# Far loads at the beginning of an even step, and the stores of a block's x on ScalarE's own DMA queue

## The diff under test

In an even step SyncE issues the six far loads right behind part 0, not behind part 1. SyncE issues no stores any more: ScalarE issues the two stores of a block's x on its own DMA queue, one rounding after the copy to `turned_x`. ScalarE's step takes the slot (0 to 3) in place of the half, so its loop holds four blocks.

```diff
--- before.py
+++ after.py
@@ -223,12 +223,6 @@
             sp.dma_start(wt3_sb[:, :], wt3).then_inc(top_loaded, 16)
 
 
-            def store_x(t, slot):
-                wait(sp, x_copied, t + 1)
-                for copy in range(2):
-                    dst = bass.AP(scratch, (2 * slot + copy) * F * N, [[P, P], [1, P]])
-                    sp.dma_start(dst, turned_x[:, slot % 2, :]).then_inc(x_stored, 16)
-
             def load_features(slot, part):
                 lo, hi = LOADS[part]
                 par = slot % 2
@@ -252,30 +246,25 @@
                         sp.dma_start(far_x[Q * r:Q * r + Q, half, :], src).then_inc(far_loaded, 16)
 
             for t in range(2):
-                store_x(t, t)
                 sp.wait_ge(x_stored, 32 * (t + 1))
                 for part in range(len(LOADS)):
                     load_features(t, part)
             load_far(0)
-            store_x(2, 2)
-            sp.wait_ge(x_stored, 96)
-            store_x(3, 3)
             sp.wait_ge(base_ready, 1)
 
             def step(t, s):
-
 
 
                 wait(sp, x_stored, 32 * min(t + 4, T) if known(t) else 32 * (t + 4))
                 load_features((s + 2) % 4, 0)
+                if s % 2 == 0:
+                    if known(t) and t == 0:
+                        sp.wait_ge(far_made, 2)
+                    load_far((s + 2) % 4)
                 wait_product(sp, t, 4)
                 load_features((s + 2) % 4, 1)
-                if s % 2 == 0:
-                    load_far((s + 2) % 4)
                 wait_product(sp, t, 5)
                 load_features((s + 2) % 4, 2)
-                if not (known(t) and t >= T - 4):
-                    store_x(t + 4, s)
                 wait_product(sp, t, 6)
                 load_features((s + 2) % 4, 3)
                 wait_product(sp, t, 7)
@@ -385,7 +374,8 @@
                 src = bass.AP(emb, (t & (2 * BPG - 1)) * ND, [[F * 2 * D, P], [2 * D, F], [1, ND]])
                 nc.scalar.activation(stage[:, par, :, :], src, ACT.Copy).then_inc(staged, 1)
 
-            def copy_x(t, par):
+            def copy_x(t, slot):
+                par = slot % 2
                 wait(act, x_turned, t + 1)
                 wait(act, x_stored, 32 * (t - 1))
                 if not (known(t) and t < 4):
@@ -395,6 +385,14 @@
                     if par == 0:
                         wait(act, far_loaded, FAR_LOADED // 2 * (t - 2))
                 nc.scalar.activation(turned_x[:, par, :], turn_x, ACT.Copy).then_inc(x_copied, 1)
+
+            def store_x(t, slot):
+
+                wait(act, x_copied, t + 1)
+                wait(act, x_stored, 32 * t)
+                for copy in range(2):
+                    dst = bass.AP(scratch, (2 * slot + copy) * F * N, [[P, P], [1, P]])
+                    nc.scalar.dma_start(dst, turned_x[:, slot % 2, :]).then_inc(x_stored, 16)
 
             def copy_base(t, par):
 
@@ -446,18 +444,23 @@
             stage_block(0, 0)
             stage_block(1, 1)
             copy_x(0, 0)
+            store_x(0, 0)
             copy_x(1, 1)
+            store_x(1, 1)
             stage_block(2, 0)
             stage_block(3, 1)
-            copy_x(2, 0)
-            copy_x(3, 1)
+            copy_x(2, 2)
+            store_x(2, 2)
+            copy_x(3, 3)
+            store_x(3, 3)
             stage_block(4, 0)
             copy_base(0, 0)
             round_far(0)
             relu0(0)
             copy_base(1, 1)
 
-            def step(t, par):
+            def step(t, s):
+                par = s % 2
                 relu0_swapped(t, 0)
                 relu0_swapped(t, 1)
                 round_pair(t, 0)
@@ -472,21 +475,23 @@
                 round_pair(t, 3)
                 round_pair(t, 4)
                 if not (known(t) and t >= T - 4):
-                    copy_x(t + 4, par)
+                    copy_x(t + 4, s)
                 round_pair(t, 5)
+                if not (known(t) and t >= T - 4):
+                    store_x(t + 4, s)
                 if not (known(t) and t == T - 1):
                     relu0(t + 1)
                 round_pair(t, 6)
                 if not (known(t) and t >= T - 2):
                     copy_base(t + 2, par)
 
-            step(0, 0)
-            step(1, 1)
-            with act.Fori(1, T // 2 - 3) as pair:
-                step(pair * 2, 0)
-                step(pair * 2 + 1, 1)
-            for t in range(T - 6, T):
-                step(t, t % 2)
+            for t in range(4):
+                step(t, t)
+            with act.Fori(1, T // 4 - 2) as four:
+                for s in range(4):
+                    step(four * 4 + s, s)
+            for t in range(T - 8, T):
+                step(t, t % 4)
 
             act.wait_ge(top_loaded, 16 * 7)
             act.wait_ge(split_used, NSP * T)
```

## What the kernel has to compute

```python
e = jnp.stack([tbl_0[ids[:, 0]], ..., tbl_31[ids[:, 31]]], axis=1)   # 1024 x 32 x 64

def _cin_layer(h, x0, W, b):
    z = jnp.einsum('bhd,bmd->bhmd', h, x0).reshape(bsz, H * M, d)
    out = jnp.einsum('bcd,oc->bod', z, W) + b[None, :, None]
    return jax.nn.relu(out)

out0 = _cin_layer(e, e, W0, b0)                  # 128 outputs
direct0 = out0[:, 64:, :]
direct1 = _cin_layer(out0[:, :64, :], e, W1, b1) # 128 outputs
z = jnp.sum(jnp.concatenate([direct0, direct1], axis=1), axis=-1)
h = jnp.concatenate([z, dense_ctx], axis=1)
h = jnp.maximum(h @ W_top1 + b_top1, 0.0)
h = jnp.maximum(h @ W_top2 + b_top2, 0.0)
y = h @ W_top3
```

## The kernel as it stood

| what | value |
|---|---|
| time, median of 3 runs | 2600.66 us (2599.2 to 2600.87) |
| the profiled execution | 2597.36 us, span 2595.5 us |
| TensorE (PE) matmuls busy | 2144.6 us, 83% |
| VectorE (DVE) busy | 1962.3 us, 76% |
| GpSimd (POOL) busy | 1931.6 us, 74% |
| ScalarE (ACT) busy | 1516.7 us, 58% |
| mean granted TensorE clock | 0.915 |
| DMA | 356.20 MB, mean 137 GB/s |
| queue of SyncE's transfers | 347.52 MB, 52.8% of 16 engines' time |
| `far_x<-features_by_row` | 384 issues of 64 KB |
| `feat<-features_by_row` | 2304 issues of 128 KB, median 3.3 us to landing |
| `features_by_row<-turned_x` | 256 issues of 64 KB, median 3.0 us to landing |

### Profiler output for the unedited kernel

One profiled execution on the slowest core, in us unless ns is written; L12 is line 12 of the kernel. 1 busy time (PEld: TensorE's weight loads), 2 busy tenths in 40 slices (PEclk: granted clock), 3 DMA queues, 4 the chain that ended last, 5 costly groups with the idle time before them and its releaser, 6 DMA issues.

```text
span 2595.5 us, 33918 instructions
## 1 busy us (share of the span) xinstructions
PE 2144.6 (83%) x7256; PEld 1427.7 (55%) x7256; DVE 1962.3 (76%) x1818; ACT 1516.7 (58%) x2146; POOL 1931.6 (74%) x1036
## 2 busy tenths in 40 slices
PE   0588888889889889889879889889889889888889
PEld 0355555556556556556556556556556556555555
DVE  2478778778778778778778778778778778877877
ACT  0366556556556556556556556556556556656655
POOL 6478778778778778778778778778778777766763
PEclk9799899898898899899899889899889899889889
DMA  3455555555655655655555555555656556555551
GB/s 90 115 149 140 141 144 140 150 136 139 151 134 142 151 135 143 151 132 144 150 131 145 149 131 146 148 130 149 145 131 157 137 138 152 133 138 146 137 135 36
DMA packets 244528, 356.20 MB, mean 137 GB/s; under 512 B 46575, under 2 KB 79727, under 8 KB 244370
## 3 DMA queue, kind: packets, MB, share of 16 engines
q1 hardware_dynamic: 236306, 347.52, 52.8%
q0 software_dynamic: 8192, 8.40, 1.8%
HBM read 338.96 MB, written 16.78 MB: 137 GB/s over the span
## 4 chain that ended last, share of the span: by engine, by line
issue 25%; DVE 21%; DMA 19%; SPq 15%; PE 11%; POOL 7%; DVEq 2%; ACT 1%; ACTq 0%; POOLq 0%
DMA feat<-features_by_row 15%; SPq L252 8%; SPq L244 7%; POOL low L306 5%; DVE full_ps L540 5%; DVE low L547 4%; DVE full L537 4%; DVE acc L562 3%; DMA far_x<-features_by_row 3%; PE out L688 3%; DVE prod L522 3%; PE out L679 2%; PE out L664 2%; PE out L681 2%; POOL emb L310 1%
## 5 line engine op out<-in xcount | busy, mean ns | idle before, releaser
L306 POOL TENSOR_TENSOR low<-full,high 128x1024 fp32r<-128x1024 f32 x640 | 1522.6, 2391 | 68.6 <-ACT high L411 60.0
L688 PE MATMUL out<-low,w_high 128*128 128x512 f32 x1792 | 626.9, 432 | 362.1 <-POOL low L306 362.1
L411 ACT ACTIVATE high<-full 128x1024 fp32r<-128x1024 f32 x640 | 674.8, 1054 | 327.0 <-DVE full L537 321.2
L679 PE MATMUL out<-high,w_high 128*128 128x512 f32 x1792 | 789.6, 441 | 4.1 <-ACT high L411 4.1
L537 DVE TENSOR_TENSOR full<-hid,feat 128x1024 f32<-128x1024 f32 x640 | 766.9, 1214 | 4.4 <-ACT hid L425 0.5
L522 DVE TENSOR_TENSOR prod<-base,feat 128x1024 f32<-128x1024 f32 x256 | 311.2, 1216 | 584.3 <-DMA feat<-features_by_row 533.5
L681 PE MATMUL out<-high,w_low 128*128 128x512 f32 x1792 | 738.8, 412 | 0.0
L688 PEld LDWEIGHTS out<-low,w_high 128*128 128x128 f32 x1792 | 345.6, 197 | 540.3 <-POOL low L306 416.4
L664 PE MATMUL out<-prod,w_sb 128*128 128x512 f32 x1024 | 534.9, 649 | 16.2 <-DVE prod L522 16.2
L318 POOL TENSOR_TENSOR far<-far_x 96x512 f32<-96x512 f32 x64 | 80.5, 1258 | 511.0 <-issue 454.4
L679 PEld LDWEIGHTS out<-high,w_high 128*128 128x128 f32 x1792 | 355.3, 198 | 117.6 <-issue 22.3
(11 more groups left out here) (79 smaller groups left out, 853.6 us busy)
## 6 DMA issues: line engine op xcount, KB each, us to landing
feat<-features_by_row SPq DMA_DIRECT2D x2304, 128.0 KB, 3.3
far_x<-features_by_row SPq DMA_DIRECT2D x384, 64.0 KB
features_by_row<-turned_x SPq DMA_DIRECT2D x256, 64.0 KB, 3.0
emb<-in_tbl_dram,ids_now POOLq DMA_INDIRECT x224, 3.9
full<-in_w_dram SPq DMA_DIRECT2D x1, 1024.0 KB, 8.2
emb<-in_tbl_dram,ids_sb POOLq DMA_INDIRECT x32, 2.4
emb<-in_wt_dram SPq DMA_DIRECT2D x1, 512.0 KB, 5.6
w_sb<-in_w_fwd_dram SPq DMA_DIRECT2D x1, 256.0 KB
```

Source lines behind the costliest of these rows:

```text
L306: nc.gpsimd.tensor_tensor(low[:, j, :, :], full[:, BY_POOL.index(i), :, :], high[:, j, :, :].bitcast(fp32), op=ALU.subtract).then_inc(low_ ...
L411: nc.scalar.activation(high[:, j, :, :], src, ACT.Copy).then_inc(high_ready, 1)
L679: nc.tensor.matmul(out1[par][:, :], w1_high[:, j, half, :], high[:, j, half, :], start=(i == 0 and half == 0), stop=False)
L688: mm = nc.tensor.matmul(out1[par][:, :], w1_high[:, j, half, :], low[:, j, half, :], start=False, stop=last and half == 1)
```

## Measured

The kernel now needs 12.9% less time.

The changed kernel takes 2263.19 us (median of 4 runs, 2261.67 to 2266.08) against 2600.26 us before: ratio 0.8705, 95% interval 0.869 to 0.872, faster by 337 us. The time lies within the predicted range (2090 to 2310 us) and 98 us above the predicted 2165 us.

What follows compares the result with a forecast made beforehand. The prediction took feature transfers to bound the kernel where the change acts. A pair falls from about 39 to about 32 us; 7 us times 62 pairs, 435 us, go away, giving 2165 us, range 2090 to 2310.

Steps and rivals of the forecast that it cites:

- the earlier far loads: SyncE's far loads: issued after part 0, from about 1218.1 instead of 1225.4, while SyncE has nothing else to do.
- the stall from 8.5 to about 1 us: VectorE's wait for features, once in every pair of blocks: should fall from 8.5 to about 1 us.
- both loaded engines start 7.3 us earlier: The about two DMA engines estimated to carry the six far loads: start 7.3 us earlier in each pair.
- 7 us off a pair of about 39 us: Time per pair of blocks: about 39 us falls to about 32, 7 us times 62 pairs, 435 us saved.
- The floor: Under the stall, nearly equal work per pair: VectorE 30.7 us, GpSimd 30.2, TensorE 33.5 at mean clock 0.915.
- ScalarE's issues: Store issues on ScalarE, 58% busy: cost 0.8 us per block, with 0.2 us per pair allowed.
- The rival of 2650 us: ScalarE's issues delay relu and roundings 0.8 us per block, stall stays whole: 2650 us; slower given 0.04.
- The 8.5 us for 384 KB at 45 GB/s: Far loads on about two DMA engines: 384 KB at 45 GB/s estimated as 8.5 us.

## Afterwards

### Why the prediction was right, and where its sum was off

**Main cause.** The kernel before lost 8.5 us in every pair of blocks because about two of the 16 DMA engines carried all six far loads (384 KB), and feature loads issued behind them on the same queue had to wait until those two had drained. The change issues the far loads 7.8 us earlier in VectorE's work, so that much of that drain runs while VectorE is still busy. VectorE's wait falls from 8.5 to 3.2 us per pair, and the time from 2600.26 to 2263.19 us. That it is the two engines and not the order, the issue time or the bytes is shown by a kernel that differs from the one before in the order of dimensions of the far loads alone (with the weights' rows to match): it took 2091.56 us, against 2598.2 us.

The Trainium skill, page "DMA: Bandwidth & Descriptors", section "Why a DMA increments its semaphore by 16 and not by 1", says that a transfer runs on the largest number up to 16 that divides the outermost dimension of both sides: by that rule, against the 32 rows of the destination, 2 for a source of 2 blocks by 16 features, and 16 for one of 16 by 2. The runs agree: a DMA share of 0.13 (2/16 = 0.125) before, and 5376 = 384 x 14 packets more with the dimensions exchanged.

**The two halves.** The forecast put the gain on the earlier far loads. Moved alone, they gave 2307.38 us, 291 us less. The stores alone made the kernel slower, 2648.52 us, 1.8%. In the new order the stores on ScalarE's queue are worth 44 us (2307.38 to 2263.19 us), 0.7 us per pair. In the traces of these two kernels the far loads leave 6.7 and 5.8 us behind the same product of VectorE (medians of the pairs from 400 to 2000 us): without stores between its feature loads SyncE is 0.9 us earlier. That this is where the 44 us come from is likely, but no run shows it. So the halves are not a sum: apart they come to 291 less 50 us, together to 337 us.

**The stall that stayed.** The prediction took the stall from 8.5 to about 1 us, because both loaded engines start 7.3 us earlier. It fell to 3.2 us, and this is the term that was mis-sized: the forecast took 7 us off a pair of about 39 us and put it at 32; it takes 33.6, and 1.6 us times 62 pairs is 99 us, the 98 us by which the time missed. The traces of the two kernels say why. Two products mark the same two places in VectorE's order: the last `prod<-hid` before the far loads are issued, and the product that ends where the stall begins. They are shown first of the kernel before (far loads issued at 1225.37, stall over at 1241.69), then of the changed one (1231.94 and 1248.85):

```profile
1211.79 1.21 DVE L533 TENSOR_TENSOR prod<-hid,feat 128x1024 f32<-128x1024 f32 x1
...
1232.24 1.21 DVE L537 TENSOR_TENSOR full<-hid,feat 128x1024 f32<-128x1024 f32 x1
```

```profile
1226.19 1.21 DVE L538 TENSOR_TENSOR prod<-hid,feat 128x1024 f32<-128x1024 f32 x1
...
1244.39 1.22 DVE L545 TENSOR_TENSOR full_ps<-hid,feat 128x1024 f32<-128x1024 f32 x1
```

From the product `prod<-hid` to the far loads it was 13.6 us and is 5.8, so they start 7.8 us earlier, even a little more than forecast. But from there to the point where VectorE stands still it was 8.1 us and is 13.7: only 5.6 us were won, and 2.2 us are lost. The wait itself ends 16.9 us after the issue of the far loads, 16.3 before. Together: 8.2 - 7.8 + 2.2 + 0.6 = 3.2 us, the wait of this pair.

**Which load is waited for.** The 2.2 us are lost because the load that stands behind the far loads is another one. Before, it was part 2, and the prediction reckoned with that. After, it is part 1, and VectorE needs part 1 one layer-0 product, 2.3 us, sooner. A wait moves with the load that is next in line.

**What the new period does.** The other 0.6 us (0.4 us in the median of the pairs from 400 to 2000 us) fits another thing that the prediction did not look at: in the shorter pair the far loads are issued while the odd step's parts still fill all 16 engines (229 GB/s at 1232 to 1234 us), and after 3 to 4 us they share the two engines with part 1. This is read from the trace; no run separates it.

**The floor.** "A pair should come to about 32 us", with about 1 us of stall in it, leaves 31 us of work. The work was right: with the far loads on all engines and nothing else changed there is no stall, and a pair takes 30.8 us (2091.56 us in all), with TensorE 96%, VectorE 94% and GpSimd 92% busy. A gain of 507 us was there to be had, and the change reached 337 us of it.

**ScalarE's issues.** The prediction allowed 0.2 us per pair for 0.8 us of issues in every block. Nothing of it shows: with the far loads spread, the kernel with the stores on ScalarE takes 2089.23 us and the one with the stores on SyncE 2091.56 us. The rival of 2650 us, a stall kept whole while ScalarE is delayed, did not come. With the stores alone moved the kernel took 2648.52 us, nearly the rival's number, but that says nothing for it: there the far loads had not moved, and the 50 us are the 0.9 us by which VectorE's wait for features grew in each pair.

**Clock.** In the pair of before, TensorE stood still for 6.4 us (1237.2 to 1243.7), and the granted clock fell from 1.00 to 0.50 of full speed (1.2 in place of 2.4 GHz) in that time:

```profile
1240.00:1242.00 2.00, 0.00 (x0) 0.00 (x0) 0.31 (x1) 0.63 (x2) 1.97 (x2) 1.00 0.14 45
...
1244.00:1246.00 2.00, 2.00 (x6) 1.52 (x6) 2.00 (x4) 0.71 (x1) 2.00 (x2) 0.50 0.22 66
```

With shorter stalls the mean rose from 0.915 to 0.99, and TensorE's busy time fell by 83 us. VectorE set the pace in both kernels: between 400 and 2000 us it waits for nothing but features in either trace. So the clock is not counted on top of the stall.

**A size in the sum.** The 8.5 us for 384 KB at 45 GB/s are 8.7 with the profile's KB of 1,024 bytes. That this is also the length of VectorE's stall is chance: in the trace of before the far product starts 14.7 us after the first far load is issued.

### What to carry to other kernels

When the DMA share in a stretch sits at a small fraction such as 0.13 although hundreds of KB are outstanding, look at the outermost dimension of the transfers at work before moving them: exchanging two dimensions was worth 507 us here, moving the same transfers forward 291 us, and the whole change on top of the exchange only 2 us more. A transfer on few engines costs most to whatever is issued behind it on the same queue, so a reorder can shift the wait to the next load rather than end it: ask which load stands behind the slow ones in the new order, and when it is needed. Here that cost 2.2 us of the 7.8 us won. And when a stall of a fifth of a period is to go, look at what else the DMA engines carry at the new start of the slow transfer, not at the old one.

### What the runs showed of the hardware that was not expected

In the rows of the kernels before and after in which about two DMA engines were busy, they moved 44 to 49 GB/s, 22 to 25 GB/s each. With all 16 busy the whole moved 204 to 233 GB/s in the rows of the changed kernel, 13 to 15 GB/s each. If the two overloaded engines slow down like the others, they get slower just when the other transfers return. That would fit the 14.7 us from the issue of the far loads to their product in the kernel before (1225.37 to 1240.03), where 384 KB at 45 GB/s are 8.7 us; but it is an estimate, since no view shows the two engines by themselves. And moving two stores of 64 KB to a second queue, with all else left, made the wait for the overloaded engines longer, 9.4 us in place of 8.5 per pair; the reason was not isolated.
